# Four-head attention: another order of one-hots, masks and stores on three engines, and lookups as two-part fp32r matmuls

## What was changed

The lookups, which were one fp32 matmul for each of eight chunks, become two fp32r matmuls for each, into the same PSUM columns: VectorE splits the destination values into a high part (rounded to fp32r) and a low part (the rest), and the transposed one-hots are widened to fp32r. Their tiles lie in storage that earlier stages used, and the gathers count on semaphores of an earlier stage. VectorE makes the one-hots ahead of `shifts`, and `neighbours` between the second and the third `add_up`. TensorE does `relatives` between the first sums and the lookups, and the transposes ahead of the score rows. ScalarE does `narrow` and `relatives` ahead of the first store, and `masks` behind the first of four stores.

```diff
+        flat_afr = AFR[:, :, :, :].rearrange("p a s d -> p (a s d)")
+        OHT_R = flat_afr[:, 960:1984].rearrange("p (k f) -> p k f", k=8)
+        LK_R = RECR[:, 3072:3072 + 128].rearrange("p (a u h) -> p a u h", a=2, u=8)
...
@@ heads_dve, shifts
                 dve.wait_ge(sem("g1_lk_ready"), half + 1)
+                whole = lk[:, 1 + 4 * v:5 + 4 * v, :]
+                high, low = LK_R[:, 0, 4 * v:4 * v + 4, :], LK_R[:, 1, 4 * v:4 * v + 4, :]
+                ch.step(nc.vector.tensor_scalar(high, whole, 1.0, None, ALU.mult))
+                nc.vector.tensor_tensor(low, whole, high, ALU.subtract).then_inc(sem("g1_lk_split"), 1)
...
@@ heads_dve, the loop
                 messages(half)
+                if half + 2 < HALVES:
+                    onehots(half + 2)
                 if half + 1 < HALVES:
                     shifts(half + 1)
-                if half + 2 < HALVES:
-                    onehots(half + 2)
-                for u in range(4):
-                    add_up(half, u)
+                add_up(half, 0)
+                add_up(half, 1)
                 if half + 2 < HALVES:
                     neighbours(half + 2)
+                add_up(half, 2)
+                add_up(half, 3)
...
@@ heads_pe, lookups
-                pe.wait_ge(sem("g1_lk_ready"), half + 1)
+                pe.wait_ge(sem("g1_lk_split"), half + 1)
                 for k in range(8):
-                    last = nc.tensor.matmul(psL[:, k * 2 * heads:(k + 1) * 2 * heads], oht[:, k, :],
-                                            lk[:, 1 + 4 * (half % 2) + k // 2, :], start=True, stop=True)
+                    for part in range(2):
+                        last = nc.tensor.matmul(psL[:, k * 2 * heads:(k + 1) * 2 * heads], OHT_R[:, k, :],
+                                                LK_R[:, part, 4 * (half % 2) + k // 2, :],
+                                                start=(part == 0), stop=(part == 1))
...
@@ heads_pe, the loop
                 sums(half, (0, 1))
+                if half + 2 < HALVES:
+                    relatives(half + 2)
                 if half + 1 < HALVES:
                     lookups(half + 1)
                 sums(half, (2, 3))
                 if half + 2 < HALVES:
-                    relatives(half + 2)
+                    transposes(half + 2)
                     score_rows(half + 2)
-                    transposes(half + 2)
...
@@ heads_act, widen
-                nc.scalar.copy(oht[:, :, :].rearrange("p k f -> p (k f)"), psX[:, :].bitcast(BF16))\
+                nc.scalar.copy(OHT_R.rearrange("p k f -> p (k f)"), psX[:, :].bitcast(BF16))\
...
@@ heads_act, the loop
                     destinations(half + 1)
-                store(half)
                 if half + 2 < HALVES:
                     narrow(half + 2)
                     relatives(half + 2)
+                store(half, (0,))
+                if half + 2 < HALVES:
                     masks(half + 2)
+                store(half, (1, 2, 3))
+                if half + 2 < HALVES:
                     widen(half + 2)
```

More of the change, by code:

```diff
@@ L488, in gat_views, with rows_sem, rows_here @@
             return v
+        flat_afr = AFR[:, :, :, :].rearrange("p a s d -> p (a s d)")
+        OHT_R = flat_afr[:, 960:1984].rearrange("p (k f) -> p k f", k=8)
+        LK_R = RECR[:, 3072:3072 + 128].rearrange("p (a u h) -> p a u h", a=2, u=8)
+        ENDS_R = RECR[:, 3200:3200 + 128].rearrange("p (a r) -> p a r", a=2)
         G3 = [ARENA[:, k:k + 8 * W260].rearrange("p (u c f) -> p u c f", u=4, c=2) for k in (0, 8 * W260, 7488)]
+        def rows_sem(k):
+            return sem(f"gathered{k % 12}")
+        def rows_here(k):
+            return 32 * (k // 12 + 1 + (NG // 8 if k % 12 < 8 else 0))
         def heads_pool(pool):
@@ L497, in heads_pool @@
                                             bass.IndirectOffsetOnAxis(ap=SRC[:, 2 * k + c:2 * k + c + 1], axis=0))\
-                        .then_inc(sem(f"g1_rows{k % 12}"), 16)
+                        .then_inc(rows_sem(k), 16)
         def heads_dve(dve):
@@ L626, in score_rows @@
                 for u in range(4):
-                    pe.wait_ge(sem(f"g1_rows{4 * (half % 3) + u}"), 32 * (half // 3 + 1))
+                    pe.wait_ge(rows_sem(4 * half + u), rows_here(4 * half + u))
                 col = G3[half % 3][:, :, :, 0:w].rearrange("p u c (h e) -> p (u c) h e", h=heads)[:, :, :, d]
@@ L728, in weights, with store @@
                     .then_inc(sem("g1_exp_done"), 1)
-            def store(half):
-                for u in range(4):
+            def store(half, groups):
+                for u in groups:
                     b = act.value_load(BROW[0:1, half * 4 + u + 1:half * 4 + u + 2], min_val=0, max_val=NB - 1)
```

## The program it belongs to

```python
def _gat(x, src, dst, W, a_src, a_dst, b, heads, ch, concat):
    h = (x @ W).reshape(n, heads, ch)
    es = (h * a_src).sum(-1)
    ed = (h * a_dst).sum(-1)
    e = jax.nn.leaky_relu(es[src] + ed[dst], SLOPE)
    m = jax.ops.segment_max(e, dst, num_segments=n)
    w = jnp.exp(e - m[dst])
    den = jax.ops.segment_sum(w, dst, num_segments=n)
    alpha = w / den[dst]
    msg = h[src] * alpha[:, :, None]
    out = jax.ops.segment_sum(msg, dst, num_segments=n)
...
```

## Where the time went without the edit

| what | value |
|---|---|
| time, median of 3 runs | 5078.66 us (5076.84 to 5080.98) |
| the profiled execution's own time | 5077.58 us |
| its span in the profile | 5075.7 us |
| mean granted TensorE clock | 0.794 of full speed |
| busy: TensorE matmul, weight load | 4044.9 us (80%), 3259.6 us (64%) |
| busy: VectorE, ScalarE, GpSimd | 2753.5 us (54%), 1822.2 us (36%), 1406.5 us (28%) |
| lookups, first and last matmul | 3455.3 and 4461.1 us |

### Its profile

One profiled execution on the slowest core, in us unless ns is written; L12 is line 12 of the kernel. 1 busy time (PEld: TensorE's weight loads), 2 busy tenths in 40 slices (PEclk: granted clock), 3 DMA queues, 4 the chain that ended last, 5 costly groups with the idle time before them and its releaser, 6 DMA issues.

```text
span 5075.7 us, 71407 instructions
## 1 busy us (share of the span) xinstructions
PE 4044.9 (80%) x20336; PEld 3259.6 (64%) x20336; DVE 2753.5 (54%) x8929; ACT 1822.2 (36%) x4001; POOL 1406.5 (28%) x1527
## 2 busy tenths in 40 slices
PE   3777799998588887989898998956877787745776
PEld 1111487787477765979788887945666666634665
DVE  5999422213777765141322313155666656679997
ACT  2887422222000003333333333312333333316886
POOL 2445510000577760000000000005544444402332
PEclk7555799999777768989899999976666656667888
DMA  4333344221333350312222131312222222300111
GB/s 125 97 97 99 79 127 130 70 78 55 103 104 105 104 94 24 108 58 86 73 73 85 62 104 40 111 34 73 65 62 61 61 59 61 58 26 26 49 50 39
DMA packets 225285, 382.35 MB, mean 75 GB/s; under 512 B 64880, under 2 KB 169041, under 8 KB 224843
## 3 DMA queue, kind: packets, MB, share of 16 engines
q1 hardware_dynamic: 153992, 246.75, 14.8%
q0 software_dynamic: 60192, 125.34, 10.6%
q10 hardware_dynamic: 10784, 6.46, 0.5%
HBM read 304.49 MB, written 73.90 MB: 75 GB/s over the span
## 4 chain that ended last, share of the span: by engine, by line
PE 52%; DVE 21%; issue 5%; ACT 4%; SPq 3%; DMA 2%; DVEq 2%; POOL 0%; ACTq 0%; POOLq 0%
PE psO L1087 15%; PE psO L658 6%; PE psO L1082 6%; PE psE L641 4%; PE psE L1046 3%; PE psL L649 3%; DVE OH L1396 3%; PE psO L226 3%; DVE ARENA L1431 2%; PE psO L1091 2%; SPq L961 2%; PE psE L1057 1%; PE psL L1051 1%; PE psX L1051 1%; DMA adjacency_blocks<-ARENA 1%
## 5 line engine op out<-in xcount | busy, mean ns | idle before, releaser
L1087 PE MATMUL psO<-ACCR,AFR 128*128 128x256 f32 x3125 | 764.7, 287 | 0.0
L169 POOL DMA_INDIRECT ARENA<-source_rows,SLOT x464 | 443.1, 955 | 772.6 <-issue 715.3
L1128 DVE SCALAR_TENSOR_TENSOR H<-psO,st,H 128x256 f32<-128x256 f32 x175 | 84.7, 484 | 1006.7 <-PE psO L1091 788.9
L496 POOL DMA_INDIRECT ARENA<-source_rows,SRC x464 | 476.0, 1026 | 528.7 <-DVE WL L568 395.2
L1087 PEld LDWEIGHTS psO<-ACCR,AFR 128*128 128x128 f32 x3125 | 587.4, 188 | 4.8 <-issue 1.7
L1082 PE MATMUL psO<-ACC,ARENA 128*128 128x257 f32 (+1 forms) x2500 | 549.8, 383 | 17.5 <-ACT ARENA L992 17.5
L996 ACT CAST AFR<-ARENA 128x3200 fp32r<-128x3200 uint16 x125 | 358.1, 2869 | 538.1 <-PE psO L1091 538.1
L1082 PEld LDWEIGHTS psO<-ACC,ARENA 128*128 128x128 f32 x2500 | 477.2, 191 | 89.0 <-ACT ARENA L992 22.5
L226 PE MATMUL psO<-ARENA,OHW 128*128 128x256 f32 x928 | 355.7, 521 | 163.2 <-DVE ATT L200 161.5
L290 POOL COPY OH<-X 128x256 f32 (+1 forms) x25 | 10.2, 409 | 1475.4 <-DVEq L1904 1445.1
L1087 PE MATMUL psO<-RECR,AFR 128*128 128x256 f32 x1750 | 417.6, 281 | 0.0
(11 more groups left out here) (445 smaller groups left out, 8224.6 us busy)
## 6 DMA issues: line engine op xcount, KB each, us to landing
ARENA<-adjacency_blocks SPq DMA_DIRECT2D x150, 800.0 KB, 4.3
adjacency_slots<-ARENA SPq DMA_DIRECT2D x405, 100.0 KB, 1.8
ARENA<-adjacency_slots SPq DMA_DIRECT2D x200, 100.0 KB, 1.9
adjacency_blocks<-ARENA SPq DMA_DIRECT2D x25, 800.0 KB, 3.5
WL<-adjacency_blocks SPq DMA_DIRECT2D x19, 800.0 KB, 4.3
ARENA<-source_rows,SLOT POOLq DMA_INDIRECT x464, 2.8
ARENA<-source_rows,SRC POOLq DMA_INDIRECT x464, 2.8
REC<-adjacency_blocks SPq DMA_DIRECT2D x6, 800.0 KB, 4.3
```

What stands on the lines that cost most here:

```text
L169: pool.indirect_dma_start(G[:, s, c, 0:width], None, table[:, :], bass.IndirectOffsetOnAxis(ap=SLOT[:, s, c:c + 1], axis=0))\
L496: pool.indirect_dma_start(G3[(k // 4) % 3][:, k % 4, c, :], None, tab260[:, :], bass.IndirectOffsetOnAxis(ap=SRC[:, 2 * k + c:2 * k + c + ...
L1087: nc.tensor.matmul(psO[:, n % 2, 0:F], AFR[:, n % 2, s, :], rows, start=(s == 0 and part == 0), stop=False)
```

## Measured

The kernel now needs 3.3% less time.

The changed kernel takes 4,909.81 us (median of 4 runs, 4,895.99 to 4,916.34) against 5,077.75 us before: a ratio of 0.9666, 95% interval 0.9644 to 0.9688, or 168 us less. All of it lies in the four-head rounds: the first select starts at 3,449.8 us in the span before and at 3,451.3 after, and behind the last sums the two need 604 and 603 us.

What follows compares the result with a forecast made beforehand. TensorE was taken to set most of a four-head round, nearly idle behind the last sums. Tail 2.2 us less 0.2 given back: 2.0 us times 57 is 114 us, plus a little for clock: 4,955 us, range 4,870 to 5,015.

Steps and rivals of the forecast that it cites:

- The shorter tail: Four-head rounds, behind the last sums: moving one-hots, relatives and masks into the sums cuts about 2.2 of 5.05 us.
- the widening cast holding select back: ScalarE in the tail: the cast, about 1 us, ahead of the ends' copy, moves select from near 17.1 to about 17.4.
- The cost on TensorE between first sums and lookups: Each four-head round: the relatives' transpose, now between sums and lookups, gives back about 0.2 us.
- the first sums cover the lookup operands: Four-head round: one-hots and split delay the lookup operands some 1.5 us, covered by the first sums at the low clock.
- The lookups in fp32r: Lookups on TensorE: still sixteen matmul records, weight load 188 ns in fp32r against 191 in fp32; no gain, no loss.
- The clock: Four-head stage, granted clock 0.62 before: a denser TensorE may get the higher clock more often, worth a little more.
- The strongest way to slower: Four-head rounds: clock stays low, late lookups eat the tail's gain, 19.3 us a round, 5,170 us; chance of slower 0.05.

## Review

### Why the prediction was right

The main cause is the order of the work on the three engines. It takes the serial chain behind the last sums (cast to bf16, relatives, masks, scan) apart, so that 2.75 instead of 5.17 us lie between the last sums and the next select: 2.42 us less in each of 57 rounds, 138 of the 168 us. The kernel went from 5,077.75 to 4,909.81 us. The new order alone, with the old lookups, took the kernel to 0.974 of its time (0.9708 to 0.9772), about three quarters of the gain, at a lower granted clock than before (0.54 in the stage, where it was 0.62). The rest is clock, and in the changed kernel it came with the timing that the split of the lookup values adds.

- **The shorter tail.** The prediction took about 2.2 us off a tail of 5.05 us, counted from the last add-up, with the widening cast holding select back by some 0.3 us. From the same add-up the changed trace shows 2.64 us, so 2.4 us came off; the cast does hold back the copy of the ends (TensorE idles 0.78 us for it in one round, 0.30 before). With the new order and the old fp32 lookups the tail is 2.75 us as well; with the new lookups and the old order it stays at 5.15 us and the kernel at 0.9987 of the time (interval 0.9972 to 1.0002).

- **The cost on TensorE between first sums and lookups.** Predicted 0.2 us a round for the moved transpose; measured 0.48. The transpose itself was sized well: with the new order alone the lookups of most rounds started 0.01 us behind the end of the first sums, where they had started 0.20 us ahead of it. The step that was mis-sized is the one that said the first sums cover the lookup operands, which come later because VectorE first makes the one-hots and the split: it named the low clock only. Where select ran mostly at that clock it holds (but for two rounds the lookups start without a wait), but in the 19 of 56 rounds whose select ran wholly or mostly at the high clock TensorE is ahead of VectorE, and the lookups wait 0.43 to 1.27 us. The later operands are still the better choice in this order: with the one-hots back behind the shifts the kernel took 4,992.78 us, because the relatives' transpose, which now precedes the lookups in TensorE's order, waits for those one-hots.

- **The lookups in fp32r.** Predicted: no gain, no loss, since the lookups keep sixteen matmul records. This held. Sixteen records took 3.54 us in fp32r and 3.42 in fp32 at the low clock, 1.92 and 1.85 at the high one; the new order and split with fp32 lookups reached 0.9627 of the time (0.9612 to 0.9641), no worse than the changed kernel's 0.9666. The Trainium skill (FP8 and Floating Point Precision, section "TensorE Precision Notes") counts four passes through the array for true fp32. The trace does not show passes; it shows two records, each with a weight load, for an fp32 matmul and one for fp32r, so that an fp32r matmul costs about half and the two of the split cost what the one in fp32 did.

- **The clock.** The prediction expected a denser TensorE to get the higher clock more often and called that "worth a little more", some 10 us in its sum (5,078.66 less 114 is 4,965, and it forecast 4,955). It was worth about 1 us a round (select 3.44 to 2.58, lookups 2.61 to 2.44), some 59 us, of which the longer way to the lookups gave back 27. This is the term that was mis-sized, and the time came out 45 us below the centre of the forecast. Filling the near-idle tail of the old kernel with matmuls that nothing reads, the order unchanged, took the kernel to 0.9871 of its time (0.9852 to 0.989) and the granted clock of the stage from 0.62 to 0.74: there the tail did hold the clock down. But a denser TensorE was not enough. With the new order alone it idled for 9% of the stage (21% before), and the clock was lower, 0.54; with the split and the wait on it added, and the lookups still in fp32, the clock was 0.72. The prediction did not weigh what the split's timing does to the clock, and that this term came out as a gain was in part luck.

What stays open: with the new order alone the kernel took 4,959.4 us, since 37 of 56 rounds fell into a repeating pattern with every phase at 1.2 GHz. The split's two VectorE operations and the wait on them, or two filling matmuls a round that nothing reads, keep it out of that pattern. That is shown; why exactly these shifts do it is not. Nor was it separated how much of the shorter tail each move on the three engines brings: apart from the one-hots, no move was taken back by itself.

The strongest way to slower, low clock throughout with late lookups, did not come about. The nearest to it, the order alone with its low rounds, still took 17.07 us a round and not 19.3, since the tail's gain does not hang on the clock.

### What to carry to other kernels

In a software-pipelined loop, look for the serial chain that the bottleneck engine waits for at the end of a round, and move each link to the earliest place where its inputs are there; then check what stands behind it in the program order of every engine, since a moved consumer needs a producer moved with it. Where TensorE idles for microseconds in each round, price the clock too: a version with a few filling matmuls in the gap measures that part without touching the order. Do not count on a shorter gap alone to bring the higher clock: the granted clock has to be read from the trace of the new order. And before splitting an fp32 operand into two parts for fp32r, count the matmul records: here the split doubled the matmuls and each had half the records, so nothing was saved.

### What the runs showed of the hardware that was not expected

A loop can stay at the low clock with TensorE nearly always busy: 15.86 of 17.10 us, single gaps of at most 0.89 us, 15.4 us of matmuls without a gap, clock 0.50, 31 rounds in a row. Two filling matmuls a round, or the small change of timing that the split makes, brought the same order to 0.70 and 0.72. It was not less idling that did it: from 3500 to 4280 us TensorE idled 68 us with the order alone and 77 us with the filling matmuls. The times spread too: runs of the order alone lay between 4,935 and 4,987 us, and the granted clock of the whole run fell with them from 0.802 to 0.791; those with two filling matmuls lay within 10 us.

An fp32 matmul shows as two matmul records and two weight loads, an fp32r matmul as one of each: 928 records for the 464 fp32 lookups of the kernel before, 928 for the 928 fp32r lookups of the changed one.
